# Gates and expert biases padded with zeros to 128 rows

### What is the reference?

```python
x = x + _layernorm(_L0_attn_ref(_layernorm(x), w_qkv, w_out))
x = x + _layernorm(_L0_ffn_ref(_layernorm(x), router_W, router_b, sW1, sb1, sW2, sb2, eW1, eb1, eW2, eb2))

# attention: 8 heads of 128, six projections qu, ku, vu, q, k, v
la = where(causal, 0.0, sigmoid(qu @ ku.T))            # look-ahead gates
su = la @ vu                                           # by blocks of 128 keys
p = softmax(where(causal, q @ k.T, -inf) - silu(su))
o = p @ v                                              # then @ w_out

# feed-forward: one shared expert and 15 routed ones, 3 of them chosen per token
shared = relu(xt @ sW1 + sb1) @ sW2 + sb2
probs = softmax(xt @ router_W + router_b)
top_p, top_i = top_k(probs, 3)
cw = zeros((n, 15)); cw[arange(n)[:, None], top_i] = top_p
h = relu(einsum('nd,edh->neh', xt, eW1) + eb1)
ye = einsum('neh,ehd->ned', h, eW2) + eb2
return shared + einsum('ned,ne->nd', ye, cw)
```

### What was edited?

The tiles `b1_raw`, `b2` and `cw_t` grow from 16 to 128 partitions, and the gates `cw` from 16 to 128 columns per token tile. GpSimd fills `b1_raw` and `b2` with zeros before their loads, and SyncE waits for that. The gates take over the memory of `qu_t`, which is read for the last time in the second attention unit; so GpSimd writes their column of ones and their columns of zeros after its work of the third unit, where one column of ones was written at the start before. The transposes of the gates and of the biases, the copy of the turned gates and the bias matmuls then all have 128 rows and columns.

```diff
-        b1_raw, b1 = sb("b1_raw", [EA, D]), sb("b1", [P, EA])
-        b2 = sb("b2", [EA, D])
+        b1_raw, b1 = sb("b1_raw", [P, D]), sb("b1", [P, EA])
+        b2 = sb("b2", [P, D])
...
-        cw, cw_t = sb("cw", [P, NT, EA]), sb("cw_t", [EA, S])
+        cw, cw_t = qu_t[:, :].rearrange("p (t e) -> p t e", t=NT), sb("cw_t", [P, S])
...
+            sp.wait_ge(s["pads_made"], 2)
             sp.dma_start(b1_raw[0:E, :], e_b1).then_inc(s["ffn_loaded"], 16)
...
-            g.memset(cw[:, :, E:EA], 1.0).then_inc(s["consts_made"], 1)
             g.memset(half_power[:, :], -0.5).then_inc(s["consts_made"], 1)
...
+            g.memset(b1_raw[:, :], 0.0).then_inc(s["pads_made"], 1)
+            g.memset(b2[:, :], 0.0).then_inc(s["pads_made"], 1)
             norms = [0]
+
+            def pad_gates():
+
+                pool.wait_ge(s["quku_made"], 2)
+                g.memset(cw[:, :, E:EA], 1.0).then_inc(s["cw_padded"], 1)
+                g.memset(cw[:, :, EA:], 0.0).then_inc(s["cw_padded"], 1)
...
                 elif u < 2 + W1_PARTS:
                     split_w1(u - 2)
+                if u == 2:
+                    pad_gates()
...
+                pe.wait_ge(s["cw_padded"], 2)
                 pe.wait_ge(s["cw_ready"], n + 1)
                 for t in range(lo, hi):
-                    last = nc.tensor.transpose(b_tail[n][0:EA, tile(t)], cw[:, t, :], ident[:, :])
+                    last = nc.tensor.transpose(b_tail[n][:, tile(t)], cw[:, t, :], ident[:, :])
...
-            nc.tensor.transpose(b_pt[0][:, 0:EA], b1_raw[:, :], ident[0:EA, 0:EA]).then_inc(s["b1_made"], 1)
+            nc.tensor.transpose(b_pt[0][:, 0:P], b1_raw[:, :], ident[:, :]).then_inc(s["b1_made"], 1)
...
-                a(cw_t[:, t], b_tail[n][0:EA, t], ACT.Copy).then_inc(s["cwt_moved"], 1)
+                a(cw_t[:, t], b_tail[n][:, t], ACT.Copy).then_inc(s["cwt_moved"], 1)
```

More of the change, by code:

```diff
@@ L273, in value_bank @@
             return bank[VALUE_BANK[k]]
-        names = """zeros_made x_loaded wo_loaded ffn_loaded rb_loaded consts_made stored
+        names = """zeros_made pads_made cw_padded x_loaded wo_loaded ffn_loaded rb_loaded consts_made stored
             wt_made wt_moved_a wt_moved_v prod_made prod_hi prod_lo wu_hi_made wu_lo_made w1_hi_made w1_lo_made
@@ L333, in castle_moe @@
         prod_dst = dict(mu=(mu_hi, mu_lo), mq=(mq_hi, mq_lo), wv=(wv_hi, wv_lo))
-        N_CONSTS = 9
+        N_CONSTS = 8
         WARM_UP = 9
@@ L369, in _ @@
             g.memset(rw[:, E:EP], 0.0).then_inc(s["consts_made"], 1)
-            g.memset(cw[:, :, E:EA], 1.0).then_inc(s["consts_made"], 1)
             g.memset(half_power[:, :], -0.5).then_inc(s["consts_made"], 1)
-            pool.wait_ge(s["consts_made"], 7)
+            pool.wait_ge(s["consts_made"], 6)
             g.affine_select(out=ident[:, :], in_=ident[:, :], compare_op=ALU.not_equal, fill=1.0, base=0,
```

### Where does the old version spend its time?

The page is one execution under the profiler, slowest core; times in us unless marked ns, Lnnn a source line. Parts: engine busy times, 40 slices in busy tenths (PEclk is TensorE's granted clock), DMA queues, the critical chain, the costliest instruction groups (busy, mean ns, idle before and its releaser), DMA issues.

```text
span 133.7 us, 2594 instructions; the slowest of 8 cores (131.8 to 133.7 us)
## 1 busy us (share of the span) xinstructions
PE 122.6 (92%) x897; PEld 115.3 (86%) x897; DVE 93.2 (70%) x308; ACT 88.4 (66%) x233; POOL 51.2 (38%) x82
## 2 busy tenths in 40 slices
PE   6529999999999999999999999999999999999920
PEld 6539979888799999999999989988999899899920
DVE  0433797509587879677887899898754589945591
ACT  3003936688777899889895876876949656477600
POOL 5300300520124565555647465445402283066321
PEclk9999999999999999999999999999999999999998
DMA  4899997800000000000000000000000000001001
GB/s 95 125 282 315 298 298 180 224 2 0 0 7 2 0 0 0 5 0 0 0 0 7 0 0 2 0 5 2 0 0 0 0 5 0 0 0 43 4 0 39
DMA packets 7501, 6.49 MB, mean 49 GB/s; under 512 B 544, under 2 KB 6720, under 8 KB 7488
## 3 DMA queue, kind: packets, MB, share of 16 engines
q1 hardware_dynamic: 7488, 6.32, 18.0%
HBM read 6.06 MB, written 0.26 MB: 47 GB/s over the span
## 4 chain that ended last, share of the span: by engine, by line
PE 81%; DMA 6%; DVE 4%; issue 3%; ACT 2%; POOLq 1%; POOL 1%; SPq 0%; DVEq 0%; ACTq 0%
PE bank L485 15%; PE bank L486 15%; PE bank L487 15%; PE bank L733 9%; PE bank L577 6%; DMA work<-in_w_qkv 6%; PE bank L546 5%; PE bank L762 3%; PE bank L779 3%; PE bank L593 2%; DVE wu_lo L1118 2%; PE bank L534 1%; PE bank L556 1%; PE bank L702 1%; PE bank L701 1%
## 5 line engine op out<-in xcount | busy, mean ns | idle before, releaser
L401 POOL TENSOR_SCALAR work<-work,row_inv 128x512 f32<-128x512 f32 (+3 forms) x32 | 17.0, 536 | 17.4 <-DVE row_inv L1181 17.4
L902 ACT ACTIVATE work<-work,neg_max 128x512 f32<-128x512 f32 (+3 forms) x32 | 17.7, 555 | 8.6 <-DVE neg_max L1173 8.5
L733 PE MATMUL bank<-w,vu 128*128 128x128 f32 x120 | 17.0, 279 | 0.0
L976 ACT ACTIVATE vu<-bank,b 128x256 f32<-128x256 f32 x32 | 14.2, 473 | 4.0 <-PE bank L487 3.9
L1173 DVE CUSTOM_DVE_ANT_0 work<-bank,work 128x512 f32<-128x512 f32 (+3 forms) x32 | 14.9, 482 | 2.1 <-POOL work L392 1.5
L733 PEld LDWEIGHTS bank<-w,vu 128*128 128x128 f32 x120 | 15.2, 191 | 0.3
L1339 DVE SCALAR_TENSOR_TENSOR late<-bank,cw,late 128x128 f32<-128x128 f32 x38 | 10.9, 344 | 3.7 <-PE bank L733 3.6
L386 POOL TENSOR_TENSOR rstd<-var_eps,half_power 128x2 f32<-128x2 f32 (+1 forms) x7 | 5.3, 756 | 20.6 <-DVE var_eps L1092 20.5
L1118 DVE TENSOR_TENSOR p_lo<-bank,p_hi 128x384 fp32r<-128x384 f32 (+2 forms) x26 | 12.2, 492 | 1.1 <-ACT p_hi L914 1.0
L577 PE MATMUL bank<-ident,work 128*128 128x128 f32 x80 | 11.7, 275 | 0.0
L392 POOL TENSOR_SCALAR_AFFINE_SELECT work<-work 128x512 f32<-128x512 f32 x8 | 5.1, 639 | 16.3 <-DVE work L1164 16.3
(11 more groups left out here) (162 smaller groups left out, 377.4 us busy)
## 6 DMA issues: line engine op xcount, KB each, us to landing
vu<-in_w_qkv SPq DMA_DIRECT2D x4, 512.0 KB, 11.2
work<-in_w_qkv SPq DMA_DIRECT2D x2, 512.0 KB, 8.8
late<-in_eW SPq DMA_DIRECT2D x1, 960.0 KB
w<-in_eW SPq DMA_DIRECT2D x1, 960.0 KB
late<-in_w_out SPq DMA_DIRECT2D x1, 512.0 KB, 13.6
x_in<-in_x SPq DMA_DIRECT2D x1, 256.0 KB, 3.3
out<-late SPq DMA_DIRECT2D x2, 128.0 KB, 2.6
late<-in_sW SPq DMA_DIRECT2D x1, 64.0 KB
```

What stands on the lines that cost most here:

```text
L401: g.tensor_scalar(probs(u, c), probs(u, c), row_inv[:, c:c + 1], 1.0, ALU.mult, ALU.mult).then_inc(s["row_normed"], 1)
L733: last = mm(YE_BANK[k % len(YE_BANK)][:, tile(t)], hidden[:, e, tile(t)], w2[:, e, :], start=True, stop=True)
L902: a(probs(u, c), probs(u, c), ACT.Exp, bias=neg_max[:, c:c + 1], scale=-1.0, accum_out=row_sum[:, c:c + 1]).then_inc(s["row_exped"], 1)
L976: a(hidden[:, e, 0:w], HID_BANK[k % len(HID_BANK)][:, 0:w], ACT.Relu, bias=b1[:, e:e + 1]).then_inc(s["hid_ready"], 1)
```

### How fast was the old version?

| what | value |
|---|---|
| time, median of 3 runs | 135.58 us (135.44 to 135.95) |
| profiled execution, span of the slowest core | 133.7 us |
| spans of the eight cores | 131.8 to 133.7 us |
| TensorE matmuls (PE) | 122.6 us busy, 92% |
| TensorE weight loads (PEld) | 115.3 us busy, 86% |
| VectorE (DVE) | 93.2 us busy, 70% |
| ScalarE (ACT) | 88.4 us busy, 66% |
| GpSimd (POOL) | 51.2 us busy, 38% |
| share of TensorE in the chain that ended last | 81% |
| mean granted TensorE clock of the eight cores | 0.981 to 0.996 |

### What was expected?

The prediction took TensorE as the bound: 1.46 us from the experts' bias products and 0.1 us at best from the first layer's, summed as 1.5 us at most, less a sixth: 1.3 us, giving 134.3 us, range 133.7 to 135.4 us.

### What happened to the run time?

Faster: a run takes 1.3% less time than it did.

The padded kernel took 134.01 us against 135.51 us before (medians of four executions each), 1.50 us less. The ratio on record is 0.9872 with a 95% interval of 0.9833 to 0.9912: 1.2 to 2.3 us faster. Medians here are of all executions, while ratios leave out those in which cores of one die showed a lower clock, such as one of 148.85 us of the padded kernel, whose other three took 133.85 to 134.06 us. The ratios of the experiments are taken against 19 executions of the kernel before, with a median of 135.73 us.

What follows compares the result with a forecast made beforehand.

Steps and rivals of the forecast that it cites:

- TensorE sets the pace there, so its time comes off the end: Stretch of the experts: TensorE holds 81% of the chain of waits, matmuls back to back; time removed there shortens the kernel.
- The 16-row products are dear because the height changes, about 0.1 us or more on either side: Experts' gate-bias products: each change between 16 and 128 rows of weights seems to cost some 0.1 us or more.
- The strongest way named to the other side: Experts' bias pairs: the 0.2 us a pair belongs to accumulation; nothing won, 0.8 us lost, 136.4 us; no separate chance given.
- 0.73 us a half, 1.46 us for both: Second-layer bias and shared expert's products: eight records a half fall from 1.66 to 0.93 us.
- The turned bias of the first layer wins 0.1 us at best: Transpose of the first layer's bias, a single product of 16 rows: padding it gains at most 0.1 us.
- The turned gates win nothing: Transposes of the gates: two records already take the usual 0.24 us, so 128 columns gain nothing.
- GpSimd's work is free: Two start memsets fit 2.81 us idle; the gates' pad, some 0.46 us, delays one normalisation 0.2 us, at no cost.
- A sixth of the gain goes behind TensorE: Kernel's close: VectorE, ScalarE and GpSimd add the experts up behind TensorE, so 1.5 us at most becomes 1.3 us.

### Why was the prediction right?

The main cause: TensorE paid some 0.19 us each time it went between weights of 16 rows and weights of 128 rows, and the padding took away those changes, on an engine whose time was the kernel's time. In each half of the tokens four float32 products stand side by side, bias products and products of the shared expert in turn, and leave eight records in the trace. These eight fell from 1.66 to 1.07 us in the first half and from 1.67 to 0.90 us in the second, and the turned bias of the first layer brought 0.24 us more. That is 1.6 us; the medians lie 1.50 us apart, and by the ratio the gain is 1.7 us (135.51 x (1 - 0.9872)), with an interval of 1.2 to 2.3 us. The prediction said 134.3 us, and 134.01 us was measured. Three of its steps missed in size, one making the gain too large and two making it too small, so they partly made up for each other.

- TensorE sets the pace there, so its time comes off the end: right. From the first half's turned gates to the second's, every core took 0.59 us less, and the first half's records had lost 0.59; from there to the end 0.76 us less, and the second half's had lost 0.77.
- The 16-row products are dear because the height changes, about 0.1 us or more on either side: right in kind, small in size. Each change costs 0.19 us, and the prediction's own 0.73 us a half is 0.18 us for each of four changes. With the rows of the bias products alone padded the kernel took 134.18 us (ratio 0.9883). With 16 rows kept but the products of one height side by side, two changes a half instead of four, it took 135.04 us (ratio 0.9945), with 0.38 us less a half. With 96 rows for the bias products of one half and 64 for those of the other, the first half took 1.05 us, as with 128 rows, and the second 1.66 us, as with 16. The strongest way named to the other side, that the 0.2 us a pair belonged to accumulation, is refuted: padded, the accumulating product took 0.22 us for two records, with the same accumulation.
- 0.73 us a half, 1.46 us for both: nearly. It was 0.59 and 0.76 us, 1.35 us, by the stretches. In the first half the first pair took 0.40 us even at full height, in the padded kernel and at 96 rows (0.38 us) alike. Its weight load starts at 103.40 us, 0.05 us behind the end of ScalarE's copy of the turned gates, and together with its matmul; the kernel before waited for this copy too. So the first half won three changes and not four. The trace fits this; no run took the wait away.
- The turned bias of the first layer wins 0.1 us at best: this term was mis-sized. It won 0.24 us, shown by the kernel with only that bias padded: 0.57 us in place of 0.82 around it, all else equal, ratio 0.9974 (0.9958 to 0.9990). The prediction took no more for this place than its price of a single change, but there are two changes, into 16 rows and back to full height. Two changes of 0.19 us are 0.38 us; the difference of about 0.14 us may be what 128 columns in place of 16 cost, which was not measured by itself.
- The turned gates win nothing: right. With the second layer's bias products alone padded, and the gates left at 16 columns, the two stretches of the experts were 0.61 and 0.76 us shorter, as much as with the whole change. In the second half it took 1.15 us from the turned gates to the bias products, before and after.
- GpSimd's work is free: right. The normalisation behind the pad of the gates came 0.17 us later against the work before it, 0.2 us forecast, and the next one still had 0.30 us to wait. From the last value matmul to the first turned gates all cores were 0.25 us shorter, the whole gain of the first layer's bias, so nothing was lost on the way.
- A sixth of the gain goes behind TensorE: wrong, nothing went. The stretch that ends with VectorE, ScalarE and GpSimd shrank by 0.76 us where the second half's records had lost 0.77, and what lies behind the last matmul took 5.7 us in both kernels. This sixth and the too small term for the first layer's bias both made the forecast too slow, and the 0.11 us too many for the bias products took back a part of it: 1.3 us against 1.6.

### What carries over to other kernels?

Where TensorE bounds, look for matmuls with few rows of weights between full ones: each change between 16 rows (64 behaved alike) and the full height cost 0.19 us here, about as much as one whole float32 product of 128 x 128 (0.22 us). Padding the rows with zeros to 128 took it away for a fill, and 96 rows did as well. Setting products of one height side by side took half of it away, for no memory at all. Where a wait already keeps a weight load from being drawn ahead, as in the first pair here, there was nothing to win: that pair took 0.41 us with the change of height and 0.40 us without it. When the start-up differs between cores by more than the effect, cut the trace at the same instructions and compare the stretches.

### What did the runs show of the hardware?

A float32 product of 128 x 128 leaves two records; with equal heights around it they took 0.22 us.

- The price is one of the change and not of the product: with two 16-row products in a row their four records took 0.64 us, 0.42 us for the first two and 0.22 us for the last two, as full ones take.
- The line lies between 64 and 96 rows: with 96 rows for the bias products the eight records of a half took 1.05 us, with 64 rows 1.66 us, the same as with 16. Nothing between 64 and 96 was tried.
- In a change of height the next weight load is not drawn ahead. At 96 rows it started 0.11 us ahead of its matmul, at 64 rows together with it.
- Few columns did not do it: in the kernel before, the load of the first half's turned gates, weights of 128 rows and 16 columns, started at 102.44 us, 0.10 us ahead of its matmul (102.54 us), between full ones.
